# Cross-attention block on eight cores: the bias key's logits move from a GpSimd product and a VectorE reduction to accumulating VectorE instructions

### What does this kernel compute?

```python
def _cross_attention(q_in, kv_in, wq, bq, wk, bk, wv, bv, wo, bo, bias_k, bias_v):
    qh = (q_in @ wq + bq).reshape(b, q_len, H, K)
    kh = (kv_in @ wk + bk).reshape(b, t, H, K)
    vh = (kv_in @ wv + bv).reshape(b, t, H, K)
    kh = jnp.concatenate([kh, jnp.broadcast_to(bias_k, (b, 1, H, K))], axis=1)
    vh = jnp.concatenate([vh, jnp.broadcast_to(bias_v, (b, 1, H, K))], axis=1)
    logits = jnp.einsum('bqhk,bthk->bhqt', qh, kh) / scale
    weights = jax.nn.softmax(logits, axis=-1)
    ctx = jnp.einsum('bhqt,bthk->bqhk', weights, vh).reshape(b, q_len, H * K)
    return ctx @ wo + bo
```

### What was edited?

One accumulating instruction per head.

VectorE multiplies the query row of each head by the difference row and accumulates the sum into `lb` in the same instruction. GpSimd's `bias_products_of` and the semaphore `products_ready` go; the waits on it go or become waits on `lb_ready`. In the steady steps the call stands behind `sums` instead of ahead of `mix_lo`, for pair n + 3 instead of n + 2.

```diff
@@ load_rows, and the load of up_bias alike
-                    sp.wait_ge(products_ready, n - ROW_SLOTS)
+                    sp.wait_ge(lb_ready, n - ROW_SLOTS)
@@ GpSimd
-            def bias_products_of(n):
-                if n > 1:
-                    pool.wait_ge(lb_ready, n - 1)
-                pool.wait_ge(bias_row_ready, n)
-                pool.wait_ge(q_rows_ready, n)
-                nc.gpsimd.tensor_tensor(bias_products[:], q_rows[:], pair_row(n, 2), ALU.mult).then_inc(products_ready, 1)
-
             def spread_weights(n):
 
                 pool.wait_ge(wb_ready, n)
-                if n > 1:
-                    pool.wait_ge(bc_done, n - 1)
+                pool.wait_ge(bc_done, n - 1) if n > 1 else pool.wait_ge(c_in_lo, 1)
@@ the order of GpSimd: the calls of bias_products_of are gone
-                    if a == 0:
-                        bias_products_of(n + 2)
                     if a + 3 < PAIRS:
                         bias_row(n + 3)
                     if a:
                         split_lo(n - 1 + AHEAD[1], 1)
-                    if a + 3 < PAIRS:
-                        bias_products_of(n + 3)
@@ VectorE, query_rows
                 if n > 1:
                     dve.wait_ge(qT_done, n - 1)
-                    dve.wait_ge(products_ready, n - 1)
@@ VectorE
             def bias_logits(n):
 
-                dve.wait_ge(products_ready, n)
-                nc.vector.reduce_sum(lb[:, n % 2], bias_products[:].rearrange("q (h d) -> q h d", h=2), AX_X).then_inc(lb_ready, 1)
+                dve.wait_ge(bias_row_ready, n)
+                dve.wait_ge(q_rows_ready, n)
+                for h in range(2):
+                    at = slice(h * DH, (h + 1) * DH)
+                    ins = nc.vector.scalar_tensor_tensor(bias_products[:, at], q_rows[:, at], 1.0, pair_rows[:, n % ROW_SLOTS, 2, at], ALU.mult, ALU.mult,
+                                                         accum_out=lb[:, n % 2, h:h + 1])
+                ins.then_inc(lb_ready, 1)
@@ the order of VectorE
-                    if a + 2 < PAIRS:
+                    if a == 0:
                         bias_logits(n + 2)
                     if 1 <= a:
                         mix_lo(n - 1)
@@
                     if a + 1 < PAIRS:
                         sums(n + 1, (lambda: query_rows(n + 3)) if a == 0 else None)
+                    if a + 3 < PAIRS:
+                        bias_logits(n + 3)
                     if a == PAIRS - 2:
                         add_out(n - 1)
```

More of the change, by code:

```diff
@@ L227, in build_program @@
         d_pair_rows = [sem(f"d_pair_rows{i}") for i in range(ROW_SLOTS)]
-        consts_ready, c_in_lo, vo0_lo, vd_ready, bias_row_ready, products_ready, spread_ready, rstd_ready, pool_chain = (
-            sem(s) for s in ("consts_ready", "c_in_lo", "vo0_lo", "vd_ready", "bias_row_ready", "products_ready", "spread_ready", "rstd_ready", "pool_chain"))
+        consts_ready, c_in_lo, vo0_lo, vd_ready, bias_row_ready, spread_ready, rstd_ready, pool_chain = (
+            sem(s) for s in ("consts_ready", "c_in_lo", "vo0_lo", "vd_ready", "bias_row_ready", "spread_ready", "rstd_ready", "pool_chain"))
         w_hi, w_lo = [sem(f"w_{s}_hi") for s in ("kq", "vo")], [sem(f"w_{s}_lo") for s in ("kq", "vo")]
@@ L328, in _ @@
                     sp.wait_ge(q_rows_ready, UP_BLOCK - 1)
-                    sp.wait_ge(products_ready, UP_BLOCK - 1)
+                    sp.wait_ge(lb_ready, UP_BLOCK - 1)
                     sp.dma_start(up_bias, up_bias_dram).then_inc(d_up_bias, 16)
@@ L405, in _ @@
                     split_lo(n0 - 1 + AHEAD[0], 0)
-                    bias_products_of(n0)
                     pool.wait_ge(c_in_hi, 1)
@@ L411, in _ @@
                         bias_row(n)
-                    bias_products_of(n0 + 1)
                     split_lo(1, 1)
```

### What does the profiler show before the change?

How to read it: one execution, slowest core, us unless ns; L and a number is a source line. 1 busy time by engine, 2 the same in 40 slices (tenths; PEclk the granted TensorE clock), 3 DMA queues, 4 the chain that set the end, 5 groups by cost and what they waited for, 6 DMA issues and landing times.

```text
span 226.1 us, 5514 instructions; the slowest of 8 cores (221.4 to 226.1 us)
## 1 busy us (share of the span) xinstructions
PE 213.3 (94%) x1399; PEld 188.6 (83%) x1399; DVE 169.1 (75%) x380; ACT 144.8 (64%) x305; POOL 144.2 (64%) x222
## 2 busy tenths in 40 slices
PE   6779999899799999999999899999999999989995
PEld 5668878699688999999898678998898999968784
DVE  1363567989999979687937779999999968775432
ACT  4355685677668767677836656588778765754430
POOL 1044589979968976665960894468998866074410
PEclk9958999999999999999999999999999999999889
DMA  5999893277594353546200058816423022000000
GB/s 98 288 277 278 176 327 108 111 155 277 153 208 149 111 171 104 186 136 178 91 7 0 0 109 215 280 77 174 159 111 96 3 95 68 29 0 0 3 0 23
DMA packets 9247, 28.44 MB, mean 126 GB/s; under 512 B 1153, under 2 KB 1921, under 8 KB 9218
## 3 DMA queue, kind: packets, MB, share of 16 engines
q1 hardware_dynamic: 9218, 28.10, 42.8%
HBM read 27.96 MB, written 0.13 MB: 124 GB/s over the span
## 4 chain that ended last, share of the span: by engine, by line
PE 80%; DVE 6%; issue 4%; DMA 3%; ACT 2%; POOL 1%; SPq 1%; DVEq 0%; ACTq 0%; POOLq 0%
PE cmix_ps L1085 18%; PE scores_ps L953 16%; PE g_ps L953 7%; PE x_ps L1096 7%; PE pT_ps L1058 7%; PE q_bank L953 6%; PE pT_ps L953 5%; DMA cT_raw<-cT 3%; PE cmix_ps L953 3%; PE q_bank L1164 2%; PE x_ps L953 2%; PE pT_ps L1066 1%; PE pT_ps L1286 1%; PE q_bank L979 1%; DVE cT_raw L738 1%
## 5 line engine op out<-in xcount | busy, mean ns | idle before, releaser
L357 POOL TENSOR_TENSOR w_kq_parts<-raw_kq,w_kq_parts 128x256 fp32r<-128x256 f32 x72 | 51.4, 745 | 28.1 <-ACT w_kq_parts L465 27.4
L357 POOL TENSOR_TENSOR w_vo_parts<-raw_vo,w_vo_parts 128x256 fp32r<-128x256 f32 x72 | 53.7, 776 | 18.1 <-ACT w_vo_parts L465 17.4
L1085 PE MATMUL cmix_ps<-probsT,c_parts 128*128 128x256 f32 x384 | 50.1, 285 | 0.3
L1085 PEld LDWEIGHTS cmix_ps<-probsT,c_parts 128*128 128x128 f32 x384 | 47.5, 191 | 1.0 <-issue 0.8
L493 ACT ACTIVATE cT_raw<-scores_ps,softmax_stats 128x512 f32<-128x512 f32 x33 | 22.7, 691 | 12.4 <-DVE softmax_stats L725 9.4
L508 ACT ACTIVATE probsT<-pT_ps 128x512 fp32r<-128x512 f32 (+1 forms) x34 | 18.4, 584 | 12.8 <-PE pT_ps L1058 12.7
L716 DVE TENSOR_REDUCE softmax_stats<-scores_ps 128x1 f32<-128x512 f32 x33 | 22.5, 683 | 3.3 <-PE scores_ps L953 2.9
L1058 PE MATMUL pT_ps<-ident,cT_raw 128*128 128x128 f32 x132 | 20.0, 280 | 2.8 <-DVE x L775 1.3
L747 DVE TENSOR_TENSOR probsT<-pT_ps,probsT 128x512 fp32r<-128x512 f32 (+1 forms) x34 | 21.4, 667 | 1.5 <-ACT probsT L508 0.9
L1058 PEld LDWEIGHTS pT_ps<-ident,cT_raw 128*128 128x128 f32 x132 | 15.1, 143 | 6.6 <-issue 5.8
L953 PE MATMUL scores_ps<-cT_parts,gS 128*128 128x512 f32 x66 | 17.4, 415 | 2.4 <-DVE cT_parts L819 2.4
(11 more groups left out here) (166 smaller groups left out, 428.7 us busy)
## 6 DMA issues: line engine op xcount, KB each, us to landing
raw_vo<-weights SPq DMA_DIRECT2D x19, 512.0 KB, 3.4
raw_kq<-weights SPq DMA_DIRECT2D x18, 512.0 KB, 5.6
pair_rows_sb<-pair_rows SPq DMA_DIRECT2D x16, 384.0 KB, 5.1
raw_kq<-first_weights SPq DMA_DIRECT2D x2, 256.0 KB, 4.2
cT_raw<-cT SPq DMA_DIRECT2D x1, 512.0 KB, 7.8
c_raw<-c_rows SPq DMA_DIRECT2D x1, 512.0 KB, 10.5
stage_bias<-stage_bias_rows SPq DMA_DIRECT2D x3, 128.0 KB, 6.7
xT_raw<-xT SPq DMA_DIRECT2D x1, 128.0 KB, 3.1
```

Source lines behind the costliest of these rows:

```text
L357: ins = nc.gpsimd.tensor_tensor(wS[half][:, s, LO, at], raw[half][:, n % RAW_SLOTS, at], wS[half][:, s, HI, at].bitcast(F32), ALU.subtract)
L1085: ins = nc.tensor.matmul(cmix_ps[:, j], cS[:, s, c, j * P:(j + 1) * P], probsT[:, part, c], start=(c == 0 and (part, s) == (HI, LO)), stop ...
```

### What were the times without the change?

| what | value |
|---|---|
| median of three runs | 227.73 us |
| profiled execution: time, span of the slowest core | 227.65 us, 226.1 us |
| TensorE (PE) busy | 213.3 us, 94% |
| VectorE (DVE) busy | 169.1 us, 75% |
| ScalarE (ACT) busy | 144.8 us, 64% |
| GpSimd (POOL) busy | 144.2 us, 64% |
| chain that ended last | PE 80%, DVE 6%, issue 4%, DMA 3%, ACT 2%, POOL 1% |

### What did the forecast say?

VectorE was taken to bound each layer's first four pairs, TensorE the later ones. Bound pairs' 4.8 us, about half taken by slack, gave +2.5 us; less 1 us, +1.5 us: 229.3 us, range 226.0 to 232.3.

### Faster or slower?

New time over old: 1.0143, so slower.

The changed kernel took 229.68 us (median of four runs, 228.6 to 231.22) against 227.13 us for the kernel before: a ratio of 1.0143, 95% interval 1.0095 to 1.0192. It is slower, by 1.0 to 1.9%.

The account below looks back on a forecast made before the run.

Parts of the forecast that it names:

- The mechanism: Early pairs: the two new VectorE instructions stretch beside GpSimd's running split, ahead of the addition into x; 0.5 to 0.7 us each.
- a loss of 1.5 us: Whole kernel: +2.5 us from bound pairs after slack, less 1 us at the second layer's start, leaves +1.5 us.
- The price of the two instructions: Early pairs, behind the normalisation and ahead of the addition into x: 0.5 to 0.7 us each, 1.2 us for both.
- the later pairs: Pairs after a layer's first four: TensorE binds, VectorE has about 1.5 us of slack after the normalisation; change free.
- The slack: Bound pairs of both layers: slack takes about half of the 4.8 us, leaving +2.5 us.
- Six pairs at 0.8 us each: Three bound pairs in each of two layers, each losing 1.2 less 0.41, 0.8 us: 4.8 us before slack.
- The gain at the second layer's start: GpSimd product at 130.31 us, before a weight split, goes: about 1 us gained, with the wait for query rows.
- The strongest other way: New instructions cost no more than the reduction; six bound pairs gain 0.4 us, kernel about 224.3 us; no separate chance given.

### Why was the prediction right?

The change gave GpSimd's products to VectorE as accumulating instructions, placed behind the normalisation; 229.3 us was forecast, within 2% of the kernel before, and 229.68 us was measured (ratio 1.0143). The mechanism was the one forecast: the new instructions stretch beside GpSimd's split of the weights and hold up the addition into x, which TensorE waits for. The size was forecast less well than the two times suggest: a loss of 1.5 us was forecast, and 1.43% of 226.55 us is 3.2 us. The times lie close together in part by luck, since the forecast was counted from 227.73 us.

- **The main cause: the new instructions wait for GpSimd.** Each multiplies two tensors that both lie in SBUF. Undisturbed one takes 0.28 us, and the two hold up what follows by 0.43 us (81.11 to 81.54 us), about what the reduction took (0.41 us). In four early pairs GpSimd's weight split runs when the second begins; the second takes 0.80 to 0.81 us, and the addition into x, which lets TensorE go on, comes that much later. With GpSimd's split held back until they are done, and nothing else altered, the ratio to the kernel before fell from 1.0143 to 0.9985 and TensorE's waits for x from 4.4 to 1.7 us. In the kernel before, holding the split until the normalisation is done gained nothing clear (0.9973, interval 0.9925 to 1.0021). The Trainium skill (GPSIMD Engine Reference, Key points) says that GpSimd shares its SBUF interfaces with VectorE and that VectorE instructions with two SBUF inputs contend for them; the trace agrees (0.28 against 0.81 us).
- **The price of the two instructions** was forecast at 1.2 us in an early pair whose time VectorE sets (0.5 to 0.7 us each). In one such pair of the second layer they held the addition into x for 0.94 us in all (156.59 to 157.53 us), the first undisturbed, the second stretched. The sum was near, its split between the two was not.
- **In the later pairs, where TensorE sets the time, the change was forecast to be free: right.** There the split starts about 1 us after them (82.49 us against 81.33), and the transposes do not wait for the addition into x.
- **The slack was put too high, and the pairs counted too many.** Six pairs at 0.8 us each were to make 4.8 us, of which slack would take half. Four pairs were hit, one in the first layer and three in the second (waits of 0.83, 0.83, 1.36 and 0.83 us, 3.85 us of 4.4 us in all), and TensorE's waits for x rose by 3.1 us, from 1.3 to 4.4 us, where 2.5 us was forecast.
- **The gain at the second layer's start did not come.** GpSimd's first product of that layer lay on the chain ahead of a weight split, and 1 us was to be gained without it. From the normalised input's low part to the first pair's first transpose lie 11.72 us before (126.86 to 138.58) and 11.86 us after (129.25 to 141.11). GpSimd's split does start 0.7 us sooner there, but the new instructions run beside it and take 0.51 and 0.81 us ahead of the maxima, where the reduction took 0.41 us.
- **The strongest other way was that the shorter way to the mix would gain.** The move has some such gain: with the old reduction moved behind the normalisation and GpSimd's product kept, the kernel took 224.74 us, ratio 0.9953 (0.9916 to 0.9991). The stretch ate more than that.
- **What stays open.** The place is not without weight: ahead of the mix's low part, where the old reduction stood, the same instructions cost 1.13%, and in the next step behind the addition into x and the context split 2.53%, each time with about 16.5 us in all. TensorE's waits say where the time went, 6.7 us for the queries' low part at the latter place, against 2.0 us for x and 0.8 us for the mix at the former, but why the former has more slack behind it was not pursued. How much of the 3.6 us that holding the split gave back came from a stretched product of the normalisation (0.68 us at 166.10 us, against 0.15 us) was not parted either; in the other three pairs that product was not stretched.

### What carries over to other kernels?

Before a product goes from GpSimd to VectorE, look at what GpSimd does at that moment in the timeline. In this kernel an instruction of VectorE with both inputs in SBUF was priced by GpSimd's neighbouring work and not by its columns (0.28 to 1.42 us for the same 128), while the reduction of one tensor kept its price (0.40 to 0.42 us at either place). If such an instruction must stand ahead of what releases TensorE, let GpSimd's long work wait for it: a later start of work with slack cost nothing here and gave 1.6% back. And a total of busy time hides this: VectorE's rose by 0.9 us while the kernel lost about 3.

### What did the runs show of the hardware that was not expected?

A VectorE instruction with two SBUF inputs did not run slower beside GpSimd here but stood until GpSimd's running instruction ended. The first layer's start in the kernel after, by the timeline:

```profile
37.62 2.42 POOL L398 TENSOR_TENSOR c_parts<-c_raw,c_parts 128x1024 fp32r<-128x1024 f32 x1
...
38.78 1.42 DVE L682 SCALAR_TENSOR_TENSOR bias_products<-q_rows,pair_rows_sb 128x128 f32<-128x128 f32 x1
```

GpSimd's subtraction of 1,024 columns ends at 40.04 us (37.62 + 2.42), the 128-column product at 40.20 us (38.78 + 1.42), 0.16 us later. In the pair at 156 us the first piece of GpSimd's split ends at 157.46 us (156.70 + 0.76) and the stretched product at 157.61 us (156.80 + 0.81), 0.15 us later. The other cores show the same. Of the 256 new instructions on the eight cores of this profile, 61 took over 0.5 us; every one began while a GpSimd instruction ran, and ended 0.14 to 0.15 us after that one's end. The other 195 took 0.275 to 0.298 us, and none of them began with more than 0.15 us of a GpSimd instruction left to run. And order decides: with the split held until the normalisation is done, the instruction that began 0.08 us ahead of it kept its 0.29 us. That other kinds of instructions follow the same rule was not counted.
